# Two matrix products woven together, staged loads and a split low-rank input at the opening of a conditional-adapter FFN with a quantized layer

## The diff under test

In the first group gate 0 and up 0 are multiplied together, two x tiles at a time, and up 0 is loaded behind the first x tiles. Unit 4 is loaded into the tile `gated` (`w_first`) and not into a raw buffer; B of pairs 0 and 1 comes straight from the input; the gather of B is cut into an early part, pairs 2 to 5, and the rest. In every group t is summed, masked, rounded and placed in two halves, each behind its half of A; ScalarE now applies the mask while rounding. Each pair rounds and splits the next B before its own silu and product; in the fifth pair loop the last unit's split comes behind the product and the quantization steps are dealt to six units instead of eight. The start of a group (`opening`) moves to the end of the loop over groups, and the SyncE program of group 0 is written out apart. The codebook is prepared behind t. TensorE begins with 17 matmuls on a tile of zeros. Cut to its core (semaphore counts, declarations and the placing of down's t are left out):

```diff
 HALF_TG = TG // 2
+WARM = 17
+EARLY = 6
...
+        w_first = gated[:, :, :].rearrange("p a n -> p (a n)")
+        b_second = x_raw[0:6 * RANK, :, :].rearrange("p a (b n) -> p (a b) n", n=2 * P)
...
             load_unit(U_G0, None, w_in[0, :, :])
             for part, loaded in zip(FIRST_PARTS, x_first_loaded):
                 sp.dma_start(x_staged[:, part, :], x_in[0, :, part, :]).then_inc(loaded, 16)
-            load_unit(U_UP0, None, w_in[1, :, :])
+                if part.start == 0:
+                    load_unit(U_UP0, None, w_in[1, :, :])
             wait(idx_ready, 1)
             first = [adapter(0, b) for b in range(BG)]
             def load_a_first(s):
@@ -290,32 +314,47 @@
                                  agu_in[first[s * (BG // 2) + b], :, :, :].rearrange("a p m n -> (a p) m n")).then_inc(w_loaded[c % 2], 16)
             load_a_first(0)
+            sp.dma_start(w_first, w_in[4 - U_P, :, :]).then_inc(w_first_loaded, 16)
+            load_a_first(1)
+            def load_b_rows(raw, n, part, loaded):
+                for b in part:
+                    rows = slice(b % 2 * RANK, b % 2 * RANK + RANK)
+                    sp.dma_start(raw[rows, b // 2, :],
+                                 bgu_in[first[b], n, :, :].rearrange("a r n -> (a r) n")).then_inc(loaded, 16)
+            def copy_b(raw, copied):
+                for c in range(1, 3):
+                    sp.dma_start(raw[32 * c:32 * c + 32, :, :], raw[0:32, :, :]).then_inc(copied, 16)
+            load_b_rows(b_raw, 0, range(BG), b_first_loaded)
+            wait(x_split, FIRST_PARTS[0].stop)
+            load_b_rows(b_second, 1, range(BG // 2), b_second_loaded)
+            wait(b_first_loaded, 16 * BG)
+            copy_b(b_raw, b_loaded)
+            load_unit(5, 0, w_in[5 - U_P, :, :])
+            load_b_rows(b_second, 1, range(BG // 2, BG), b_second_loaded)
+            load_unit(6, 0, w_in[6 - U_P, :, :])
             for b in range(BG):
-                rows = slice(b % 2 * RANK, b % 2 * RANK + RANK)
-                sp.dma_start(b_raw[rows, b // 2, :],
-                             bgu_in[first[b], 0, :, :].rearrange("a r n -> (a r) n")).then_inc(b_first_loaded, 16)
-            load_a_first(1)
-            load_unit(4, 0, w_in[4 - U_P, :, :])
-            wait(b_first_loaded, 16 * BG)
-            for c in range(1, 3):
-                sp.dma_start(b_raw[32 * c:32 * c + 32, :, :], b_raw[0:32, :, :]).then_inc(b_loaded, 16)
-            for b in range(BG):
-                if b == BG // 2:
-                    load_unit(5, 0, w_in[5 - U_P, :, :])
-                gather_b(0, b // 4, b % 4, first[b])
+                if b == 2:
+                    wait(b_second_loaded, 16 * BG)
+                    copy_b(b_second, b_second_copied)
+                if b == 6:
+                    load_unit(7, 0, w_in[7 - U_P, :, :])
...
-                wait(b_gathered, (g + 1) * (16 * BG))
-                with loop(sp, 2) as i:
+                def pairs(i):
                     for k in range(16):
-                        if k % 4 == 0:
+                        load_unit(8 + k, half + i * 8,
+                                  w_in[bass.ds(i * 16 + (8 + k - U_P), 1), :, :].rearrange("a p n -> (a p) n"))
+                        if k % 2 == 0:
+                            q = i * 8 + (2 + k // 2)
+                            if first_group and i == 0 and k == 0:
+                                wait(b_early_gathered, 16 * BG)
+                            if first_group and i == 0 and k == 2 * (EARLY - 2):
+                                wait(b_rest_gathered, 16 * BG)
+                            load_b(g * LN_B + q,
+                                   bgu_g[bass.ds(g, 1), bass.ds(q, 1), :, :, :].rearrange("a t r c n -> (a t r) c n"), 2 * P)
+                        if k % 4 == 1:
                             gather_d(g, i, k // 4, adapter(g, i * 4 + k // 4))
-                        if k % 4 == 2 and not last:
+                        if k % 4 == 3 and not last:
                             one = adapter(g + 1, i * 4 + k // 4)
                             gather_a(g + 1, i, k // 4, one)
                             gather_b(g + 1, i, k // 4, one)
-                        if k % 2 == 1:
-                            q = i * 8 + (k + 1) // 2
-                            load_b(g * LN_B + q,
-                                   bgu_g[bass.ds(g, 1), bass.ds(q, 1), :, :, :].rearrange("a t r c n -> (a t r) c n"), 2 * P)
-                        load_unit(6 + k, half + i * 8,
-                                  w_in[bass.ds(i * 16 + (6 + k - U_P), 1), :, :].rearrange("a p n -> (a p) n"))
+                        if first_group and i == 0 and k < BG:
+                            gather_b(0, k // 4, k % 4, first[k], slice(EARLY, FT), b_rest_gathered)
+                if first_group:
+                    for i in range(2):
+                        pairs(i)
+                else:
+                    with loop(sp, 2) as i:
+                        pairs(i)
...
-            def place_gu(g):
-                copy(gated[0:NARROW, 1, :].rearrange("r (s n) -> r s n", s=NPAIR),
-                     t_wide[NARROW:P, :].rearrange("r (s w n) -> r s w n", s=NPAIR, w=2)[:, :, 0, :]).then_inc(t_lower, 1)
-                act.wait_ge(t_masked_s, 2 * g + 1)
-                copy(t_rounded[0:NARROW, :], t_masked[0:NARROW, :]).then_inc(t_rounded_s, 1)
-                act.wait_ge(t_rounded_s, 2 * g + 1)
+            def place_gu(g, s):
+                copy(by_pair(t_lower_rows, s), wide(NARROW, s)[:, :, 0, :]).then_inc(t_lower, 1)
+                act.wait_ge(t_summed, 11 * g + 3 * s + 3)
+                for m in range(2):
+                    nc.scalar.activation(by_token(t_rounded, s, m), by_token(t_rest, s, m), ACT.Copy,
+                                         scale=mask_gu[0:NARROW, BG // 2 + m:BG // 2 + m + 1]).then_inc(t_rounded_s, 1)
+                act.wait_ge(t_rounded_s, 5 * g + 2 * s + 2)
                 for c in range(2):
                     for m in range(2):
-                        last = copy(t_gu[32 * c:32 * c + 32, m, :, :],
-                                    f32(t_rounded[32 * m:32 * m + 32, :]).rearrange("r (s n) -> r s n", s=NPAIR))
+                        last = copy(t_gu[32 * c:32 * c + 32, m, 2 * s:2 * s + 2, :],
+                                    f32(by_pair(t_rounded[32 * m:32 * m + 32, :], s)))
                 last.then_inc(t_hi_placed, 1)
...
+            act.wait_ge(zero_made, 1)
+            copy(t_rounded[:, :], x1[:, 1, :]).then_inc(zero_rounded, 1)
             act.wait_ge(w_loaded[0], 16)
             copy(w_hi[:, U_G0, :], w_raw[:, U_G0, :]).then_inc(w_rounded, 1)
             for part, loaded in zip(FIRST_PARTS, x_first_loaded):
                 act.wait_ge(loaded, 16)
                 for j in range(part.start, part.stop):
                     copy(x_hi[:, j, :], x_staged[:, j, :]).then_inc(x_rounded, 1)
-            act.wait_ge(w_loaded[1], 16)
-            copy(w_hi[:, U_UP0, :], w_raw[:, U_UP0, :]).then_inc(w_rounded, 1)
-            for c in range(U_A, SLOTS):
-                round_unit(c, 0)
-            round_ab(0, PIECES[0][1], q_b_first)
+                if part.start == 0:
+                    act.wait_ge(w_loaded[1], 16)
+                    copy(w_hi[:, U_UP0, :], w_raw[:, U_UP0, :]).then_inc(w_rounded, 1)
+                    round_ab(0, PIECES[0][1], q_b_first)
+            for c in (U_A, U_A + 1):
+                act.wait_ge(w_loaded[c % 2], 16 * (1 + BG // 2))
+                for hi, _, raw in a_parts(c):
+                    copy(hi, raw).then_inc(a_first_rounded, 1)
+            def opening(g, first=False):
+                base, half = g * U_FFN, g * (U_FFN // 2)
+                def done(v):
+                    act.wait_ge(unit_done, base + (v + 1))
+                done(U_G0)
+                if first:
+                    act.wait_ge(w_first_loaded, 16)
+                    copy(w_hi[:, 0, :], w_first).then_inc(w_rounded, 3)
+                    act.wait_ge(w_split, 5)
+                    act.wait_ge(b_loaded, 32)
+                    copy(b_stack[:, :, :], b_raw[:, :, :]).then_inc(b_rounded, 1)
+                else:
+                    round_unit(4, half)
+                    round_b(g * LN_B, 2 * P)
+                    done(U_UP0)
+                    round_unit(5, half)
+                for s in range(2):
+                    done(U_A + s)
+                    place_gu(g, s)
+                if first:
+                    round_unit(5, half)
+                round_unit(6, half)
+                act.wait_ge(lora_done, g * FT + 1)
+                if first:
+                    act.wait_ge(b_second_copied, 32)
+                    copy(b_stack[:, :, :], b_second).then_inc(b_rounded, 1)
+                else:
+                    round_b(g * LN_B + 1, 2 * P)
+                silu_pair(g * FT, 0)
+                round_act(g * FT, 0, act_hi[:, 0:1, :])
+                round_unit(7, half)
...
```

(222 more changed lines are left out.)

58 lines of the change are left out of this document (13 added, 45 removed).

## The program it belongs to

```python
# x: (32, 64, 1024) f32; itok (32,): adapter of each batch entry; codebook (32,)
# layer 0: F = 2752, adapters of rank 16 chosen by itok
def lora_add(base, inp, A, B):
    t = einsum('bri,bni->bnr', A[itok], inp)
    return base + einsum('bor,bnr->bno', B[itok], t) * 0.5
gate = lora_add(einsum('bnh,fh->bnf', x, W_gate), x, A_gate, B_gate)
up   = lora_add(einsum('bnh,fh->bnf', x, W_up),   x, A_up,   B_up)
act  = silu(gate) * up
x    = x + lora_add(einsum('bnf,hf->bnh', act, W_down), act, A_down, B_down)
# layer 1: a 1024 x 1024 weight rounded to a codebook of 32 values
delta = lora_B @ lora_A * 0.5
normalized = (weight + delta) / exp(scale_log)        # per group of 128
w_eff = codebook_value(normalized) * exp(scale_log) + delta
x    = x + x @ w_eff.T
```

## The kernel as it stood

| | us |
|---|---|
| median of 3 runs (lowest to highest) | 1788.02 (1784.97 to 1788.17) |
| profiled execution, its own time | 1786.19 |
| its span in the profile | 1784.6 |
| TensorE busy | 1757.0 (98%) |
| VectorE busy | 1505.5 (84%) |
| ScalarE busy | 649.4 (36%) |
| GpSimd busy | 155.7 (9%) |
| mean granted TensorE clock | 0.995 |

### One profiled run, no edit

The page is one execution under the profiler, slowest core; times in us unless marked ns, Lnnn a source line. Parts: engine busy times, 40 slices in busy tenths (PEclk is TensorE's granted clock), DMA queues, the critical chain, the costliest instruction groups (busy, mean ns, idle before and its releaser), DMA issues.

```text
span 1784.6 us, 28165 instructions
## 1 busy us (share of the span) xinstructions
PE 1757.0 (98%) x8192; PEld 1466.5 (82%) x8192; DVE 1505.5 (84%) x2964; ACT 649.4 (36%) x815; POOL 155.7 (9%) x292
## 2 busy tenths in 40 slices
PE   6999999999999999999999999999999999999999
PEld 5788888888888888888888888888888888888887
DVE  5888988988898888987998888987999898896554
ACT  4433334324433334324433344324433343222321
POOL 5000000110000000010000001011001001000000
PEclk9899999999999999999999999999999999999999
DMA  7655543554655544554555545454554445445553
GB/s 215 196 168 179 169 133 127 182 171 131 192 179 171 156 147 145 168 166 149 181 175 172 162 128 171 154 166 145 159 154 143 141 134 175 154 144 193 188 188 101
DMA packets 161520, 288.87 MB, mean 162 GB/s; under 512 B 17938, under 2 KB 99490, under 8 KB 161074
## 3 DMA queue, kind: packets, MB, share of 16 engines
q1 hardware_dynamic: 149010, 256.96, 44.3%
q0 software_dynamic: 12448, 31.33, 7.4%
HBM read 266.91 MB, written 44.11 MB: 174 GB/s over the span
## 4 chain that ended last, share of the span: by engine, by line
PE 90%; DVE 5%; DMA 2%; issue 1%; ACT 1%; SPq 1%; DVEq 0%; ACTq 0%
PE gate_ps L1110 8%; PE gate_ps L1111 8%; PE gate_ps L1112 8%; PE up_ps L1112 8%; PE up_ps L1110 8%; PE up_ps L1111 8%; PE t_wide L1110 6%; PE t_wide L1112 6%; PE out_ps L1110 6%; PE t_wide L1111 6%; PE out_ps L1112 6%; PE out_ps L1111 6%; PE gate_ps L1140 2%; PE up_ps L1140 2%; PE t_wide L1225 1%
## 5 line engine op out<-in xcount | busy, mean ns | idle before, releaser
L559 ACT ACTIVATE w_hi<-w_raw 128x1024 fp32r<-128x1024 f32 x320 | 342.0, 1069 | 840.2 <-PE up_ps L1112 243.1
L757 DVE TENSOR_TENSOR w_lo<-w_raw,w_hi 128x1024 fp32r<-128x1024 f32 x300 | 366.8, 1223 | 133.5 <-ACT w_hi L559 130.0
L870 DVE COPY_PREDICATED room<-q_mask,code_ps 128x256 f32<-128x256 uint8 (+1 forms) x840 | 362.4, 480 | 2.9
L1110 PE MATMUL gate_ps<-x_both,w_hi 128*128 128x512 f32 (+1 forms) x712 | 282.9, 397 | 8.7 <-DVE x_both L764 8.7
L1112 PE MATMUL gate_ps<-x_both,w_lo 128*128 128x512 f32 (+1 forms) x712 | 279.4, 392 | 0.0
L1111 PE MATMUL gate_ps<-x_both,w_hi 128*128 128x512 f32 (+1 forms) x712 | 279.2, 392 | 0.0
L864 DVE TENSOR_SCALAR q_mask<-room,thr 128x256 uint8<-128x256 f32 (+1 forms) x840 | 273.2, 366 | 0.7
L1110 PE MATMUL up_ps<-x_both,w_hi 128*128 128x512 f32 x672 | 262.7, 391 | 0.2 <-DVE w_lo L757 0.2
L1111 PE MATMUL up_ps<-x_both,w_hi 128*128 128x512 f32 x672 | 262.4, 390 | 0.0
L1112 PE MATMUL up_ps<-x_both,w_lo 128*128 128x512 f32 x672 | 262.4, 390 | 0.0
L1110 PEld LDWEIGHTS gate_ps<-x_both,w_hi 128*128 128x128 f32 x712 | 135.4, 190 | 35.2 <-DVE x_both L764 9.0
(11 more groups left out here) (163 smaller groups left out, 2398.3 us busy)
## 6 DMA issues: line engine op xcount, KB each, us to landing
w_raw<-w_in SPq DMA_DIRECT2D x268, 512.0 KB, 3.8
b_raw<-bgu_gathered SPq DMA_DIRECT2D x261, 128.0 KB, 2.5
w_raw<-weff_scratch SPq DMA_DIRECT2D x32, 512.0 KB, 4.1
bgu_gathered<-bgu_in SPq DMA_DIRECT2D x32, 352.0 KB
x_scratch<-x POOLq DMA_DIRECT2D x32, 256.0 KB, 4.0
out<-x SPq DMA_DIRECT2D x31, 256.0 KB, 2.3
ad_gathered<-ad_in SPq DMA_DIRECT2D x32, 192.0 KB
w_raw<-ad_gathered SPq DMA_DIRECT2D x12, 512.0 KB, 3.5
```

Of the source, the lines that this page charges most:

```text
L559: return nc.scalar.activation(dst, src, ACT.Copy)
L757: done = nc.vector.tensor_tensor(by_tile(w_lo, c % SLOTS), raw_by_tile(c, last), f32(by_tile(w_hi, c % SLOTS)), ALU.subtract)
L870: add(lambda: nc.vector.copy_predicated(target, q_mask[:, 2 * (i % 3) + chain, 0:width], code_of.to_broadcast([P, width])), after=0, befor ...
L1110: mm(out_ap, w_hi_ap, m_hi, start=start, stop=False)
```

## Forecast, written ahead of the run

TensorE, busy 98% of the span, was taken to bound the kernel; 12 us from group 0's opening and 3 from the later groups sum to -15 us, giving 1773 us, 8 times in 10 between 1766 and 1782.

## On the chip

Slower: a run takes 0.69% more time than it did.

| | before | after |
|---|---|---|
| median, us (lowest to highest) | 1788.1 (1784.97 to 1790.57) | 1800.01 (1797.35 to 1803.36) |
| span of the profiled execution | 1784.6 | 1798.1 |
| TensorE busy | 1757.0 (98%) | 1767.2 (98%) |
| VectorE busy | 1505.5 (84%) | 1508.5 (84%) |
| mean granted TensorE clock | 0.995 | 0.991 |

The kernel is slower: the ratio of after to before is 1.0069, 95% interval 1.0057 to 1.008. TensorE is busy 98% of both spans, so this share tells nothing of the 13.5 us between them.

A forecast was written before the change was run, and what follows sets the result against it.

The forecast's parts named there:

- The opening of group 0: Group 0, 25 to 60 us: waits and slow clock could give back at most 18 us, of which 12 were taken.
- The codebook, now 4.3 us of VectorE: Group 0's opening: 21 codebook steps, about 5 us, stand before unit 6 and the second B, so not all comes back.
- What stayed is also what was named: Group 0's opening: t's two halves still follow B's first split on VectorE, so not all of 18 us returns.
- The zeros: Start of the kernel: they run before x is there and cost nothing unless they outlast the 8.7 us.
- The later openings: Later groups: of 5.6 us of waits left, B's rounding first, t in halves and the late unit save 3.
- The step that failed: Later groups: B's rounding first was counted, with t in halves and the late unit, towards saving 3 us.
- The way given for a slower time: Fifth pair loop: 71 steps in six units, VectorE behind, some 4 us lost in four groups, about 1794 us; slower 0.06.

## Afterwards

### Why the prediction was wrong

The main cause of the slower time is one place in VectorE's order of work. The change put the split of the next B ahead of the pair's product, so nothing stands between the product and the rest of act, which waits for ScalarE's rounding of that product, 0.63 us and the handing over. VectorE idles there 73.0 us in 80 pairs, where it was 2.8 us in 4, comes to the end of each group's pair loops late, and TensorE waits for the last B split 3.2 to 3.6 us in three groups and in several waits in the first. With VectorE's order alone put back the kernel took 1770.8 us instead of 1800.0; with the new order kept and the gap filled with quantization steps it took 1771.2 us. The denser deal of the quantization steps in the fifth pair loop made the loss larger: with the steps dealt to eight units again the new order cost 11.4 us (1783.0 us against 1771.6 with the old order), with six 29.6 us (1800.0 against 1770.4).

- The opening of group 0 was forecast to give back 12 us and gave 10.0, up to the second pair loop. The waits that gate 0 and up 0 together, the early A and the second B from the input were to remove are gone or small (x from 8.7 to 1.2 us, A from 2.2 to nothing, the second B from 3.9 to 0.2); what each of them won alone was not tried. The codebook, now 4.3 us of VectorE ahead of unit 6 and the second B, held up little, as the 0.2 us show. What stayed is also what was named: TensorE still waited 4.7 us for t, 4.4 before, and from 37 to 60 us, behind this wait, its granted clock was 0.86. VectorE began t at 29.77 us, when the first B was split, and ScalarE had waited 4.48 us for that B's copies to land, until 27.43 us. This was the timeline after the change:

```profile
27.43 1.06 ACT L612 ACTIVATE b_stack<-b_raw 96x1024 fp32r<-96x1024 f32 x1 [4.48 <-DMA b_raw<-b_raw]
```

- The zeros were expected to cost nothing unless they outlast the wait for x. They ran from 2.93 to 8.58 us and x followed at 9.02, so they did not. What they gain was not tried apart. The traces show part of it: before the change eight intervals between the first matmuls on x, from 9.34 to 12.75 us, were 0.42 or 0.43 us, and behind the zeros they are 0.23 or 0.24 us, though the granted clock reads 1.00 in both. Eight times 0.2 us is an estimated 1.6 us. How much of it reaches the end is not shown, as TensorE then waits 1.6 us for up 0's weight and 0.8 us for x.
- The later openings were forecast, with the other waits of the later groups, to give 3 us; the three openings alone gave 4.0, with t in halves and the earlier split of unit 5. With the pair loops wholly as before the kernel took 1773.9 us. That this meets the forecast of 1773 us is in part luck: the opening of group 0 gave 2 us less than its term, the openings of the later groups 1 us more than theirs, and what the pair loops were to save is not in this run. With the old order and the late last unit kept the kernel took 1770.4 and 1771.6 us (six units and eight), 2.3 to 3.5 us less, which the intervals do not separate.
- The step that failed is the one that counted B's rounding and split ahead of the pair's product among the savings. It looked at the waits to be shortened, 5.6 us left for all the later groups, of which TensorE's for B at the end of a group's pair loops is 0.4 us, and put the cost of the move at nothing; what B's split had covered where it stood was left out. Measured, the move cost 29.6 us with the denser deal and 11.4 us without it. The idle time could have been foreseen: the trace before shows product, B's split and rest of act without a gap, and ScalarE's rounding, 0.63 us, under B's split of 1.22 us.
- The way given for a slower time, VectorE behind in the fifth pair loop, 4 us lost in each of four groups and about 1794 us, had the place right and the cause only in part. The loss was 8.8, 6.1, 6.1 and 5.8 us. The deal of 71 steps to six units, which it blamed, is harmless by itself as far as can be told: with VectorE's and ScalarE's old order 1770.4 us with six and 1771.6 with eight. It costs some 17 us by the medians, 1800.0 against 1783.0, only where the gaps have used up VectorE's reserve. The prediction counted VectorE busy for 287 of 320 us there; the new idle time, 17.6 us a group, takes half of the 33 us left.
- From the start of the fifth pair loop to the first piece in down the four groups lost 8.8, 6.1, 6.1 and 5.8 us, 26.8 in all, and nearly half of this is not waiting. TensorE's waits for B in these stretches after the change (0.72, 2.46, 2.04; 1.08, 3.56; 3.55; 3.19) sum to 16.6 us, before they were 1.7. The other 12 us, 26.8 less the 14.9 more of waiting, go with the lower clock behind the long waits. These are the four stretches after the change (length, busy us of the engines, granted clock, DMA share, GB/s); before it the clock was 1.00 in each:

```profile
232.46:311.10 78.64, 73.41 (x328) 59.89 (x327) 66.78 (x133) 32.26 (x43) 5.38 (x10) 0.96 0.43 140
634.67:710.60 75.93, 71.29 (x328) 58.85 (x327) 64.07 (x126) 31.05 (x41) 5.38 (x10) 0.98 0.42 137
1034.16:1110.09 75.93, 72.38 (x328) 59.98 (x326) 62.90 (x125) 31.25 (x41) 5.38 (x10) 0.96 0.43 137
1433.61:1509.17 75.56, 72.37 (x327) 60.23 (x326) 62.13 (x124) 31.12 (x41) 5.34 (x10) 0.95 0.42 138
```

What the clock lacks to 1, times the length, is by estimate some 11 us.

The Trainium skill, Perfetto Trace Analysis, section Optimization Strategy, advises to look at the gaps on the engine in question and at whose semaphore ends them. In this trace it is VectorE's gap, 0.70 us ended by ScalarE, that explains TensorE's; TensorE's own waits name only B's split, the last operation in line.

### What to carry to other kernels

Before an operation is moved forward, look at what it covers where it stands: if the operation behind it waits for another engine's answer to the one ahead, the moved one leaves a gap in every round. Such a gap can be filled with independent work, as the quantization steps did here, and then the early place cost nothing that could be told. An engine off the critical path has a reserve, and changes that draw on it do not simply add: the denser deal alone cost nothing that could be told, the gaps alone 11.4 us, and both together 29.6 us.

### What the runs showed of the hardware

A wait of TensorE cost nearly twice its length here: 14.9 us more of waiting at the ends of the pair loops came to 26.8 us, since the granted clock fell behind the long ones (0.73 from 690 to 694 us, behind 3.56 us, 0.65 from 278 to 282 us, behind 2.46 us, and 1.00 behind 0.42 us). The factor is not fixed: in the second group 4.2 us more of waiting came to 6.1 us, in the third 3.1 us more came to 6.1 us too. The hand-over itself is short: VectorE's product ends, ScalarE's rounding of 0.63 us runs, and VectorE goes on, with 0.70 us of idle time in the 16 pairs that are written out apart. In the 64 pairs inside the loop it was 0.94 to 1.04 us; why is not shown. One such pair:

```profile
60.73 0.69 DVE L1065 TENSOR_TENSOR act_both<-gated,act_both 128x512 f32 x1 [0.97 <-ACT act_both L612]
```
